# Expert weights loaded during the attention before, split in two stages ahead of the sort, and expert numbers packed into five registers

### What is the reference?

```python
def _L1_ffn_ref(x, gate_w, gate_b, up_w, up_b, gp_w, gp_b, down_w, down_b):
    ...
    scores = jax.nn.softmax(xf @ gate_w.T + gate_b, axis=-1)
    top_w, top_idx = lax.top_k(scores, K)
    top_w = top_w / (top_w.sum(-1, keepdims=True) + 1e-20)
    comb = jnp.zeros((N, E), xf.dtype).at[jnp.arange(N)[:, None], top_idx].add(top_w)
    def step(acc, p):
        uw, ub, gw, gb, dw, db, w = p
        h = jax.nn.silu((xf @ gw.T + gb) * (xf @ uw.T + ub))
        return (acc + w[:, None] * (h @ dw.T + db), None)
    ...
# layers 0 and 3: silu(xe @ w_gate) * (xe @ w_up), then @ w_down, no biases; hidden sizes 352, 408, 512
```

### What was edited?

The weights' loads go to the end of the SP program of the attention before. Splits go to the head projection (down and gate weights) and the following norm (up weights), in layer 0, which has no head projection, all into the norm; VectorE makes the trailing halves of the down weights. Seven expert numbers at a time are packed as octal digits into one integer; TensorE loads five of these before the tiles and takes each number by shift and mask. The biases are loaded as four rows per half, split by VectorE in the router, and added by one product of 512 columns for gate and one for up. The second half of the results is loaded by ScalarE's queue.

```diff
@@ -138,11 +138,24 @@
             for c in range(NCH):
                 nc.tensor.matmul(psum[:, c, 0:CH], spread[:, c, :], rstd[:], start=True, stop=True).then_inc(rstd_ready, 1)
+        @block.gpsimd
+        def _(pool):
+            if held is not None:
+                if alone:
+                    held.clear(pool)
+                    held.trailing(pool, nc.gpsimd, 0)
+                held.trailing(pool, nc.gpsimd, 1)
         @block.scalar
         def _(act):
             for c in range(NCH):
                 act.wait_ge(centred, c + 1)
                 nc.scalar.activation(sq[:, c, :], cen[:, c, :], ACT.Square).then_inc(squared, 1)
+            if held is not None:
+                if alone:
+                    held.leading(act, 2)
+                    held.leading(act, 0)
+                held.leading(act, 1)
             act.wait_ge(inverted, 1)
             nc.scalar.activation(rstd[:], rstd[:], ACT.Sqrt).then_inc(rooted, 1)
@@ -153,6 +166,8 @@
                 dve.wait_ge(mean_ready, c + 1)
                 nc.vector.tensor_tensor(cen[:, c, :], src[:, c * CH:(c + 1) * CH], psum[:, c, 0:CH],
                                         ALU.subtract).then_inc(centred, 1)
+            if alone:
+                held.trailing(dve, nc.vector, 2)
             dve.wait_ge(var_ready, NCH)
             nc.vector.tensor_scalar(rstd[:], psum[:, VAR_BANK, 0:CH], EPS, None, ALU.add).then_inc(scaled, 1)
             dve.wait_ge(scaled, 1)
...
@@ -222,6 +237,8 @@
                         reach(sp, o_ready, k, 2, j)
                         sp.dma_start(cx[1 - j][:], ctx_d[2 * k + j + 1]).then_inc(cx_in[1 - j], 16)
             over_pairs(sp, step, PEELED)
+            for to, source, loaded in ahead:
+                sp.dma_start(to, source).then_inc(loaded, 16)
         @block.tensor
         def _(pe):
...
@@ -1925,6 +1946,19 @@
         @block.sync
         def _(sp):
             sp.dma_start(wo[:], wo_d).then_inc(wo_in, 16)
+            if held.biases_d is not None:
+                held.bias_loads(sp)
+        @block.scalar
+        def _(act):
+            held.leading(act, 2)
+            held.leading(act, 0)
+        @block.gpsimd
+        def _(pool):
+            if held.biases_d is not None:
+                held.bias_clear(pool)
+            held.trailing(pool, nc.gpsimd, 0)
         @block.tensor
         def _(pe):
@@ -1939,9 +1973,10 @@
                 dve.wait_ge(y_ready, c + 1)
                 x = xT[:, c * CH:(c + 1) * CH]
                 nc.vector.scalar_tensor_tensor(x, psum[:, c, 0:CH], bo[:], x, ALU.add, ALU.add).then_inc(x_done, 1)
...
@@ -1980,15 +2015,6 @@
         def _(act):
             act.wait_ge(exp_ready, 1)
             nc.scalar.activation(prob[:], logit[:], ACT.Exp).then_inc(exp_done, 1)
-            held.leading(act, (0, 1))
-            if held.biases_d is not None:
-                held.bias_leading(act)
-        @block.gpsimd
-        def _(pool):
-            if held.biases_d is not None:
-                held.bias_clear(pool)
-            held.trailing(pool, (0, 1))
         @block.vector
@@ -2001,6 +2027,8 @@
                 ins.then_inc(step_done, 1)
                 dve.wait_ge(step_done, done)
+            if held.biases_d is not None:
+                held.bias_pair(dve)
             dve.wait_ge(logit_ready, 1)
             wide_bias = bias[0:RTOK, :, :].broadcast_to([RTOK, NR, E])
             raw = psum[0:RTOK, 0, 0:NR * E].rearrange("p (i e) -> p i e", i=NR)
...
+    def pairs(self, held):
+        E2, sb = E, lambda n, s, dt=F16: held.enter_context(self.nc.sbuf_tensor(f"{self.name}_{n}", s, dt))
+        P, NF, W = self.P, self.NF, self.W
+        self.hi = [sb("gate_hi", [D, E2, W]), sb("up_hi", [D, E2, W]), sb("down_hi", [P, E2, NF, D])]
+        self.lo = [sb("gate_lo", [D, E2, W]), sb("up_lo", [D, E2, W]), sb("down_lo", [P, E2, NF, D])]
+        if self.biases_d is not None:
+            self.row = sb("bias", [64, 2 * E * P + E * D], F32)
+            self.row_hi = sb("bias_pair", [64, 2 * E * P + E * D])
...
-        if self.biases_d is not None:
-            for row, source in zip(self.rows, self.biases_d):
-                for r in (0, 32):
-                    moves.append((row[r:r + 1, :], source.rearrange("e f -> (e f)").rearrange("(o n) -> o n", o=1)))
         return [(to, source, self.loaded) for to, source in moves]
+    def all_loaded(self):
+        return 16 * (2 + self.NF)
...
+    def trailing(self, eng, on, n, first=0, last=None):
+        cut = list(zip(self.parts(n, self.lo[n]), self.parts(n, self.hi[n]), self.parts(n, self.whole[n])))
+        for i, (lo, hi, whole) in list(enumerate(cut))[first:last]:
+            eng.wait_ge(self.hi_done[n], i + 1)
+            on.tensor_tensor(lo, whole, hi, ALU.subtract).then_inc(self.lo_done[n], 1)
...
+    def bias_clear(self, pool):
+        self.nc.gpsimd.memset(self.row[:], 0.0).then_inc(self.bias_done, 1)
+    def bias_loads(self, sp):
+        P, NF = self.P, self.NF
+        sp.wait_ge(self.bias_done, 1)
+        for r in (0, 32):
+            for n in range(2):
+                sp.dma_start(self.row[r:r + NF, E * P * n:E * P * (n + 1)].rearrange("f (e p) -> f e p", e=E),
+                             self.biases_d[n].rearrange("e (f p) -> f e p", f=NF)).then_inc(self.bias_in, 16)
+            sp.dma_start(self.row[r:r + 1, 2 * E * P:], self.biases_d[2].rearrange("e d -> (e d)").rearrange(
+                "(o n) -> o n", o=1)).then_inc(self.bias_in, 16)
+    def bias_pair(self, dve):
+        dve.wait_ge(self.bias_in, 16 * 6)
+        self.nc.vector.tensor_copy(self.row_hi[:], self.row[:]).then_inc(self.bias_done, 1)
+        dve.wait_ge(self.bias_done, 2)
+        self.nc.vector.tensor_tensor(self.row_hi[32:64, :], self.row[32:64, :], self.row_hi[32:64, :],
+                                     ALU.subtract).then_inc(self.bias_done, 1)
...
@@ -2543,7 +2573,10 @@
...
-        passed, expert, expert_i = sb("passed", [1, NTILE, E]), sb("expert", [1, NTILE]), sb("expert_i", [1, NTILE], I32)
+        passed, expert, digits = sb("passed", [1, NTILE, E]), sb("expert", [1, NTILE]), sb("digits", [1, NTILE])
+        packed, packed_i = sb("packed", [1, NTILE // PACK]), sb("packed_i", [1, NTILE // PACK], I32)
+        pieces = sb("pieces", [64, NF * TS], F16) if mode == "bias" else None
+        first_rows = sb("first_rows", [64, TS], F16) if mode == "bias" else None
...
@@ -2589,7 +2623,7 @@
...
-                for k in range(K):
+                for k in range(1):
                     of = picked_d[T * k:T * (k + 1)].rearrange("(i p) d -> p i d", p=RTOK)
                     sp.dma_start(back[:, k, 4 * c:4 * c + 4, :], of[:, 4 * c:4 * c + 4, :]).then_inc(back_in[c], 16)
@@ -2620,10 +2654,11 @@
...
             last.then_inc(found_ready, 1)
-            pe.wait_ge(expert_done, 3)
-            pe.wait_ge(held.lo_done, held.ready())
+            pe.wait_ge(expert_done, 5)
+            packs = [pe.value_load(packed_i[0:1, g:g + 1], min_val=0, max_val=E ** PACK - 1) for g in range(NTILE // PACK)]
+            held.wait(pe)
             if mode == "bias":
-                pe.wait_ge(held.row_done, 6)
+                pe.wait_ge(pieces_done, 2)
             def turn(j):
                 pe.wait_ge(gathered[j % NG], ring(j, NG))
@@ -2640,10 +2675,11 @@
                     for x, (a, b) in enumerate(PAIRS):
                         part = (held.hi, held.lo)[a][n][:].rearrange("d e f -> d (e f)")
                         last = nc.tensor.matmul(out, part[:, bass.ds(e * W + f * P, P)], xt[j % 2][:, b, :],
-                                                start=x == 0, stop=x == 2 and mode != "bias")
-                    if mode == "bias":
-                        last = nc.tensor.matmul(out, held.row_hi[n][:, bass.ds(e * W + f * P, P)], units[:, 1, :],
-                                                start=False, stop=True)
+                                                start=f == 0 and x == 0, stop=f == NF - 1 and x == 2 and mode != "bias",
+                                                skip_group_check=True)
+                if mode == "bias":
+                    last = nc.tensor.matmul(psum[0:P, bank + j % 2, 0:NF * TS], held.row_hi[:, bass.ds(e * P + E * P * n, P)],
+                                            pieces[:], start=False, stop=True, skip_group_check=True)
                 return last
             def down(j, e):
@@ -2658,13 +2694,13 @@
                                                 part[:, bass.ds(e * (NF * D) + f * D, D)],
                                                 start=f == 0 and x == 0, stop=f == NF - 1 and x == 2 and mode != "bias")
                 if mode == "bias":
-                    last = nc.tensor.matmul(out, units[:, 1, :], held.row_hi[2][:, bass.ds(e * D, D)], start=False, stop=True)
+                    last = nc.tensor.matmul(out, first_rows[:], held.row_hi[:, bass.ds(e * D + 2 * E * P, D)], start=False, stop=True)
                 last.then_inc(y_ready, 1)
             turn(0)
```

(127 more changed lines are left out.)

7 lines of the change are left out of this document (3 added, 4 removed).

### What did one profiled run look like?

One profiled execution on the slowest core, in us unless ns is written; L12 is line 12 of the kernel. 1 busy time (PEld: TensorE's weight loads), 2 busy tenths in 40 slices (PEclk: granted clock), 3 DMA queues, 4 the chain that ended last, 5 costly groups with the idle time before them and its releaser, 6 DMA issues. The chain is left out here.

```text
span 4395.1 us, 103499 instructions
## 1 busy us (share of the span) xinstructions
PE 3781.6 (86%) x35966; PEld 2637.9 (60%) x35966; DVE 2768.8 (63%) x5125; ACT 2286.5 (52%) x4741; POOL 1619.2 (37%) x1087
## 2 busy tenths in 40 slices
PE   6776669999999287799999999999878999999857
PEld 4554546666665166487777777777634555555546
DVE  2112438888888633587777777777547677676553
ACT  1111337777776233366566566566424666665532
POOL 0001618777777542222322323323003333333153
PEclk8987889999999599799999999999988999999979
DMA  4553143333332101611121211111223222222212
GB/s 116 139 140 109 49 96 92 98 91 100 89 105 50 56 27 34 203 62 53 65 67 52 68 65 56 64 65 55 81 80 92 70 78 73 77 74 74 86 29 52
DMA packets 223929, 344.32 MB, mean 78 GB/s; under 512 B 25987, under 2 KB 156800, under 8 KB 222882
## 3 DMA queue, kind: packets, MB, share of 16 engines
q1 hardware_dynamic: 216934, 326.46, 25.7%
q0 software_dynamic: 6720, 13.78, 1.2%
HBM read 210.09 MB, written 40.83 MB: 57 GB/s over the span
## 5 line engine op out<-in xcount | busy, mean ns | idle before, releaser
L1255 ACT ACTIVATE a_pThi<-psum 125x512 f16<-125x512 f32 x672 | 381.3, 601 | 513.4 <-PE psum L1136 513.3
L1819 DVE TENSOR_REDUCE a_tops<-psum 112x2 f32<-112x1000 f32 x384 | 444.0, 1196 | 170.7 <-PE psum L1586 170.7
L1357 DVE TENSOR_REDUCE a_tops<-psum 128x1 f32<-128x500 f32 x672 | 437.1, 679 | 175.8 <-PE psum L1123 175.8
L1123 PE MATMUL psum<-a_cThi,a_qx 128*128 128x500 f16 x1344 | 448.2, 389 | 71.3 <-issue 67.5
L916 DVE TENSOR_REDUCE a_ntop<-psum 125x16 bf16<-125x896 f32 x384 | 417.4, 1087 | 125.9 <-PE psum L726 117.4
L861 POOL TENSOR_TENSOR a_f<-a_p 125x896 f32<-125x896 f32 x192 | 400.7, 2087 | 212.8 <-ACT a_p L805 212.4
L1154 PE MATMUL psum<-a_vhi,a_pThi 125*128 125x128 f16 x2688 | 474.6, 219 | 0.4 <-DVE a_a L1338 0.4
L1154 PE MATMUL psum<-a_vhi,a_pTlo 125*128 125x128 f16 x2688 | 472.9, 219 | 0.0
L1154 PE MATMUL psum<-a_vlo,a_pThi 125*128 125x128 f16 x2688 | 472.7, 219 | 0.0
L1715 ACT ACTIVATE a_p<-psum 125x448 f32<-125x448 f32 x768 | 375.7, 541 | 162.8 <-PE psum L1623 158.1
L805 ACT ACTIVATE a_p<-psum 125x448 f32<-125x448 f32 x768 | 375.5, 541 | 119.6 <-PE psum L734 115.0
(11 more groups left out here) (378 smaller groups left out, 8413.2 us busy)
## 6 DMA issues: line engine op xcount, KB each, us to landing
a_ctxT<-in_ctxT SPq DMA_DIRECT2D x96, 750.0 KB, 4.4
a_ks<-a_khi SPq DMA_DIRECT2D x512, 93.8 KB, 2.1
a_ks<-a_klo SPq DMA_DIRECT2D x384, 93.8 KB, 2.2
sa_ctxT<-in_ctxT SPq DMA_DIRECT2D x32, 750.0 KB, 15.1
sa_cx<-in_ctx SPq DMA_DIRECT2D x32, 750.0 KB
a_cx<-in_ctx SPq DMA_DIRECT2D x32, 750.0 KB
qx_scratch<-a_stage SPq DMA_DIRECT2D x4, 3584.0 KB, 12.6
a_qx<-qx_scratch SPq DMA_DIRECT2D x32, 448.0 KB, 3.4
```

The source lines that it names most:

```text
L1123: last = nc.tensor.matmul(psum[:, m, 0:500], qx[j][:, q, r * 128:(r + 1) * 128], cT[j][c][:, keys], start=n == 0, stop=n == 2)
L1255: nc.scalar.activation(pT[s % 2][0][:, 4 * i:4 * i + 4, :].rearrange("p t n -> p (t n)"), psum[0:KT, T_BANK + i, :], ACT.Copy).then_inc(hi ...
L1357: nc.vector.tensor_reduce(tops[:, s, m:m + 1], psum[:, m, 0:500], AX.X, ALU.max).then_inc(tops_done, 1)
L1819: nc.vector.tensor_reduce(tops[0:QTOP, 2 * half:2 * half + 2, i, m], psum[0:QTOP, pair_at(n):pair_at(n) + 2, 0:500], AX.X, ALU.max).then_i ...
```

### What were the times without the change?

| what | value |
|---|---|
| median of three runs | 4394.79 us |
| the profiled execution's own time | 4396.92 us |
| its span in the trace | 4395.1 us |
| TensorE busy | 3781.6 us (86%) |
| VectorE busy | 2768.8 us (63%) |
| ScalarE busy | 2286.5 us (52%) |
| GpSimd busy | 1619.2 us (37%) |
| mean granted TensorE clock | 0.927 of full speed |

### What did the forecast say?

The prediction took TensorE to set the pace in the tiles and VectorE ahead of them, slowed by GpSimd's splits. Its terms, 59 + 15 + 84 + 3 - 26 = 135 us off, gave 4262 us, range 4230 to 4305.

### Did it help?

New time over old: 0.9534, so faster.

The changed kernel takes 4191.06 us (median of four runs, 4181.21 to 4195.9) against 4393.96 us before: a ratio of 0.9534, 95% interval 0.9516 to 0.9552, or 203 us less. The profiled execution's span fell from 4395.1 to 4190.3 us. TensorE's busy time fell by 48 us only, to 3734.1 us, so most of the gain is idle time that went away.

What follows compares the result with a forecast made beforehand.

Steps and rivals of the forecast that it cites:

- Expert numbers in five registers: Expert tiles of three stages: five loads replace 35 per stage, removing the 0.56 to 0.57 us gap per tile; about 59 us off.
- One bias product for four: Biased layer's 35 tiles: two wide bias products replace eight, estimated at half their cost; 0.4 us a tile, 15 us off.
- Stretches ahead of the tiles without GpSimd's splits: Router and sort, where GpSimd's splits slow VectorE: 84 us off, 15 in the first layer and 20 in the last.
- Results' loads on two queues: Loading of the results, shared by two queues: 3 us off.
- What moves comes back in part: Moved splits lengthen each head projection by 8 us and the norms by 10 together, mostly the first: 26 us back.

### Why was the prediction right and wrong?

The prediction was 4262 us, 4230 to 4305; measured were 4191. The direction was right, and the terms that it named came to a sum close to what it forecast; one of them, the bias products, came near by luck. The step that failed is one that it never took: it put the stages that the change doesn't touch at nothing, without a reason. The attention of layer 2, of which no line was changed, went from 1482.5 to 1399.7 us, and these 83 us are the largest single part of the 203. Without them the kernel would have taken about 4274 us (4191 + 83), inside the range.

The main cause of what the prediction missed is where a loop lies in TensorE's code. That attention runs a loop of 1686 TensorE instructions a turn. In the kernel before, every jump back stalled TensorE for 4.0 us on average, 9 packets of 16 KB went over the instruction queue for each, and the clock was granted at half for 6.3 us on average behind the pause: 82.8 us over 13 jumps, 6.4 each. Shorter expert tiles in layers 0 and 1 (677 TensorE instructions fewer) moved the loop to a place where it needs no fetch. With 110 instructions added in an idle stretch ahead of the loop, the changed kernel took 4264.7 us, with 40 added 4190.9. With 91 added to the kernel before, and nothing of the change, it took 4313.3 us against 4390.9; 677 fewer and 91 more lie three blocks of 256 instructions apart. So the number of instructions ahead of the loop, and no work of the change, decides over 74 to 78 us of the kernel's time in these runs.

What bears on this in the Trainium skill is in the page "Runtime: NRT & Kernel Launch", section "Instruction fetch mechanics". It says that instructions come in blocks of 16 KB, 256 to a block; the traces agree, with one packet of 16 KB per about 256 instructions. It also says that a taken branch whose target isn't in the current window of two pages forces a fetch before execution goes on. By that a loop of 1686 instructions would fetch at every jump back; in the kernel before it did, with a pause and nine packets each time, and in the kernel after it did at none. The same section gives TensorE's memory as 2048 instructions, which makes eight blocks. By that figure alone a turn of 1686 instructions would always fit, and it did not, in the kernel before and with 110 instructions added. In both points the measurement decides.

The terms of the forecast, one by one (its 4262 us are the 135 us of their sum below the profiled execution's 4396.92; from the median of 4394.79 they would give 4260):

- Expert numbers in five registers: 59 us forecast for 105 tiles, from a gap of 0.56 us a tile. With the loads put back tile by tile, the tiles took 46.7 us more. The mechanism is right; the size was off because the prediction counted the whole gap as gone, and in the chain of waits after, 0.15 us of idle time stands behind the transposes instead.
- One bias product for four: 15 us forecast, 20.4 measured as what is left in layer 1's tiles (165.4 before, 145.0 with the loads put back). A product of 512 columns cost 0.35 us against 4 x 0.11. The prediction put the two wide products at half the cost of the eight; at 0.70 us against 0.88 they cost four fifths, and that saves 0.18 us a tile, 6 us in 35 tiles. The term came near by luck. For the other 14 us the timelines show places and no reason. From the kernel before to the one with the loads put back, a tile's up part with its bias became 0.43 us shorter, its down part 0.17 and its gate part 0.06 (worked out from the starts of TensorE's rows, means of 22 tiles). The three products of an up piece, for one, take 0.17 us from piece to piece in the changed kernel, where a piece with its bias product takes 0.34 in the kernel before, 0.23 without the 0.11. No run here isolates why.
- Stretches ahead of the tiles without GpSimd's splits: 84 us forecast. Layer 1 gave 46.8 (norm to router 7.8, router 12.7, sort 26.3) where 49 were forecast, layer 0 gave 14.1 for 15, layer 3 17.2 for 20: 78.2 together. The cause is shown for layer 1: 16 spare GpSimd splits there, which do nothing else, took a comparison from 0.29 back to 1.70 us and the kernel from 4191.1 to 4212.0 us. The Trainium skill has this in the page "SBUF — State Buffer", section "Who interferes with whom": the pair of ports that GpSimd and VectorE share is an exclusive lock, and a VectorE instruction with two inputs from the state buffer contends with a GpSimd instruction that reads it. The trace agrees: the comparison, with two such inputs, lasted 1.70 us, as long as one GpSimd split (13.72 us for eight).
- Results' loads on two queues: 3 us forecast; the three layers' ends together moved by 1.1 us.
- What moves comes back in part: 26 us forecast, 8 for each head projection and 10 for the norms. Measured were 8.0 and 9.3 us in the head projections and 5.6 in the norms of layers 0 and 3: 22.9.

Together the named terms give 46.7 + 20.4 + 78.2 + 1.1 - 22.9 = 123.5 us against 135 forecast. The attention of layer 2 adds 82.8, and small differences in the other stages take the sum to the 205 between the spans.

### What carries over to other kernels?

A long unrolled kernel with a large loop on one engine has a cost that no operation shows: if idle time put down to "issue" recurs at each jump back and the instruction queue moves many packets, try some tens of idle-time instructions ahead of the loop (91 here) before tuning anything else, and judge every change of instruction count with the loop's place held fixed. Keep GpSimd's element-wise work out of stretches in which VectorE runs a chain of short operations. Moved into the head projections and norms here, the splits cost 22.9 us where 78.2 came free. Load small numbers that an engine needs per tile as a few packed words, but count the idle time that stays (0.15 us of 0.56 a tile here).

### What did the runs show of the hardware that was not expected?

- A loop of 1686 TensorE instructions a turn ran 13 jumps back without a pause at one place in the program and with a pause of 4.0 us at each at another; the step lies between 51 and 110 instructions more ahead of the loop than in the changed kernel (1397.3 us for the stage with the expert numbers loaded tile by tile, which adds 51, and 1471.0 with 110). When a later turn was fetched at all, nine packets of 16 KB came with each jump, where the loop's first turn had met seven.
- In the kernel before, each such pause was followed by 6.3 us on average at a granted clock of 0.50, and a turn lost 6.4 us where the pause alone was 4.0. With 110 instructions added to the changed kernel the pauses were as long, the clock was low for 47.8 us instead of 82.0, and a turn lost 5.5 us.
- A short VectorE operation on two tiles of the state buffer lasted as long as one GpSimd subtraction (1.70 us for 0.29 us of work), while a reduction in the same stretch kept its 0.29 us.
